# State space stage: squares, coefficients and half of the products on GpSimd beside VectorE's powers

### Which function is being tuned?

```python
dt = jnp.exp(log_dt)
A = -jnp.exp(inv_A_real) + 1j * A_imag
B = B_ri[..., 0] + 1j * B_ri[..., 1]
C = C_ri[..., 0] + 1j * C_ri[..., 1]
dtA = A * dt[:, None]
dA = (1.0 + dtA / 2) / (1.0 - dtA / 2)
C_term = C * B[None]
log_dA = jnp.log(dA)
V = jnp.exp(log_dA[:, :, None] * jnp.arange(L))
K = 2.0 * jnp.einsum('chn,hnl->chl', C_term, V).real
```

### What was edited?

GpSimd squares z six times to z^64, makes the powers of z^64 and the coefficients, and makes the products of two quarters (0 and 1); VectorE makes those of quarters 2 and 3. GpSimd needs only z for this, so it starts when VectorE has copied z from PSUM. The order of the quarters on TensorE, ScalarE and SyncE is 0, 2, 3, 1. The sign of `baim` comes from a negated 2B_im and conjugated powers (`nat[1]` is negated) in place of a negation afterwards. The buffer of zeros now lies in `gim`.

```diff
+        pm = [sb(f"pm{n}", [P, P // 4 * GM]) for n in range(4)]
...
-        zero = sb("v_zero", [P, SEQ // P * D])
+        zero = gim[:].rearrange("p h a c -> p (h a c)")[:, 0:SEQ // P * D]
+        QUARTERS = [(0, "pool", 1), (2, "dve", 1), (3, "dve", 2), (1, "pool", 2)]
+        def products(eng, t, q, scratch):
+            heads = slice(P // 4 * q, P // 4 * (q + 1))
+            shape = [P, P // 4, AN, NB]
+            t1, t2, t3, t4 = (scratch[k][:, 0:AN * NB * P // 4].rearrange("p (h a c) -> p h a c", a=AN, c=NB) for k in range(4))
+            cr, ci = (ct[:, k, heads].unsqueeze(2).to_broadcast(shape) for k in range(2))
+            br, bi = (b[:, heads].unsqueeze(3).to_broadcast(shape) for b in (bare, baim))
+            t.mark(eng.tensor_tensor(t1, br, cr, ALU.mult))
+            t.mark(eng.tensor_tensor(t2, bi, ci, ALU.mult))
+            t.mark(eng.tensor_tensor(t3, br, ci, ALU.mult))
+            t.link(eng.tensor_tensor(t4, bi, cr, ALU.mult))
+            t.mark(eng.tensor_tensor(gre[:, heads], t1, t2, ALU.add))
+            return eng.tensor_tensor(gim[:, heads], t4, t3, ALU.subtract)
...
             def _(pool):
...
+                mark(pool.memset(ure[:, :, 0], 1.0))
+                mark(pool.memset(uim[:, :, 0], 0.0))
+                pool.wait_ge(one_ready, 1)
+                mark(pool.tensor_scalar(b2t[:, 1], b2t[:, 1], -1.0, None, ALU.mult))
+                mark(pool.tensor_scalar(nat[1][:], wim[:, :, 1], -1.0, None, ALU.mult))
+                link(pool.tensor_scalar(nat[0][:], wre[:, :, 1], 1.0, None, ALU.mult))
+                for n in range(6):
+                    a, b = ([nat[2 * (m % 2) + k][:] for k in range(2)] for m in (n, n + 1))
+                    out = (ure[:, :, 1], uim[:, :, 1]) if n == 5 else (b[0], b[1])
+                    t1, t2, t3 = (pm[k][:, 0:P] for k in range(3))
+                    mark(pool.tensor_tensor(t1, a[0], a[0], ALU.mult))
+                    mark(pool.tensor_tensor(t2, a[1], a[1], ALU.mult))
+                    link(pool.tensor_tensor(t3, a[0], a[1], ALU.mult))
+                    mark(pool.tensor_tensor(out[0], t1, t2, ALU.subtract))
+                    link(pool.tensor_tensor(out[1], t3, t3, ALU.add))
+                for j in range(2, AN):
+                    times(ure[:, :, j:j + 1], uim[:, :, j:j + 1], ure[:, :, j - 1:j], uim[:, :, j - 1:j], ure[:, :, 1:2], uim[:, :, 1:2], rows(1))
+                bb = (b2t[:, k].unsqueeze(2).to_broadcast([P, P, AN]) for k in range(2))
+                times(bare[:], baim[:], ure[:], uim[:], *bb, rows(AN))
+                pool.nop().then_inc(ba_ready, 1)
+                pool.wait_ge(ct_ready, 4)
                 pool.wait_ge(zeroed, 16 * NB)
+                for q, maker, nth in QUARTERS:
+                    if maker == "pool":
+                        products(pool, t, q, pm).then_inc(g_pool, 1)
+                        pool.wait_ge(g_pool, nth)
...
-                for q in range(4):
-                    pe.wait_ge(g_ready, q + 1)
+                pe.wait_ge(w_ready, 1)
+                for q, maker, nth in QUARTERS:
+                    pe.wait_ge({"dve": g_ready, "pool": g_pool}[maker], nth)
...
-                mark(v.tensor_copy(ure[:, :, 1], wre[:, :, BN]))
-                link(v.tensor_copy(uim[:, :, 1], wim[:, :, BN]))
-                for j in range(2, AN):
-                    cmul(ure[:, :, j:j + 1], uim[:, :, j:j + 1], ure[:, :, j - 1:j], uim[:, :, j - 1:j], ure[:, :, 1:2], uim[:, :, 1:2])
-                cmul(bare[:], baim[:], ure[:], uim[:], over(b2t[:, 0], AN), over(b2t[:, 1], AN))
-                link(v.tensor_scalar(baim[:], baim[:], -1.0, None, ALU.mult))
+                v.nop().then_inc(w_ready, 1)
                 v.wait_ge(ct_ready, 4)
-                for q in range(4):
...
+                v.wait_ge(ba_ready, 1)
+                for q, maker, nth in QUARTERS:
+                    if maker == "dve":
+                        products(v, t, q, tm).then_inc(g_ready, 1)
+                        v.wait_ge(g_ready, nth)
```

More of the change, by code:

```diff
@@ L117, in vandermonde @@
         stored = sem("v_stored")
-        zero = sb("v_zero", [P, SEQ // P * D])
+        zero = gim[:].rearrange("p h a c -> p (h a c)")[:, 0:SEQ // P * D]
         zero_ready, zeroed = sem("v_zero_ready"), sem("v_zeroed")
+        one_ready, w_ready, ba_ready = sem("v_one_ready"), sem("v_w_ready"), sem("v_ba_ready")
+        pool_dve, g_pool = sem("v_pool"), sem("v_g_pool")
+        QUARTERS = [(0, "pool", 1), (2, "dve", 1), (3, "dve", 2), (1, "pool", 2)]
         id_ready, known, sq_ready = sem("v_id_ready"), sem("v_known"), sem("v_sq_ready")
+        def products(eng, t, q, scratch):
[10 more added lines that the diff above has]
+            return eng.tensor_tensor(gim[:, heads], t4, t3, ALU.subtract)
         with nc.Block() as block:
@@ L140, in _ @@
                 sp.dma_start(br[:], io["br"].unsqueeze(0).to_broadcast([P, NE])).then_inc(loaded, 16)
-                for q in range(4):
-                    sp.wait_ge(bank_out, 2 * (q + 1))
+                for i, (q, _, _) in enumerate(QUARTERS):
+                    sp.wait_ge(bank_out, 2 * (i + 1))
                     for n in (q, q + 4):
@@ L154, in _ @@
                                    pattern=[[-1, P]], channel_multiplier=1).then_inc(id_ready, 1)
-                pool.memset(zero[:], 0.0).then_inc(zero_ready, 1)
+                pool.memset(zero, 0.0).then_inc(zero_ready, 1)
                 pool.wait_ge(zero_ready, 1)
@@ L158, in _, with times @@
                 for b in range(NB):
-                    pool.dma_start(acc2_d[SEQ * b:SEQ * b + SEQ, :].rearrange("(p t) d -> p (t d)", p=P), zero[:]).then_inc(zeroed, 16)
+                    pool.dma_start(acc2_d[SEQ * b:SEQ * b + SEQ, :].rearrange("(p t) d -> p (t d)", p=P), zero).then_inc(zeroed, 16)
+                t = Tally(pool, pool_dve)
+                link, mark = t.link, t.mark
+                def times(ore, oim, ar, ai, br, bi, rows):
+                    t1, t2, t3, t4 = (rows(k) for k in range(4))
+                    mark(pool.tensor_tensor(t1, ar, br, ALU.mult))
+                    mark(pool.tensor_tensor(t2, ai, bi, ALU.mult))
+                    mark(pool.tensor_tensor(t3, ar, bi, ALU.mult))
+                    link(pool.tensor_tensor(t4, ai, br, ALU.mult))
+                    mark(pool.tensor_tensor(ore, t1, t2, ALU.subtract))
+                    link(pool.tensor_tensor(oim, t3, t4, ALU.add))
@@ new lines, in rows @@
+                def rows(n):
+                    return lambda k: pm[k][:, 0:P * n].rearrange("p (h n) -> p h n", n=n)
+                mark(pool.memset(ure[:, :, 0], 1.0))
[4 more added lines that the diff above has]
+                link(pool.tensor_scalar(nat[0][:], wre[:, :, 1], 1.0, None, ALU.mult))
@@ L175, in _ @@
                                    ps[:, 1 + q].rearrange("p (c r h) -> p c r h", c=2, r=2), ACT.Copy).then_inc(ct_ready, 1)
-                for q in range(4):
-                    act.wait_ge(bank_full, q + 1)
+                for i, (q, _, _) in enumerate(QUARTERS):
+                    act.wait_ge(bank_full, i + 1)
                     for n in (q, q + 4):
@@ L246, in _ @@
                 mark(v.memset(wim[:, :, 0], 0.0))
-                mark(v.memset(ure[:, :, 0], 1.0))
-                mark(v.memset(uim[:, :, 0], 0.0))
                 v.wait_ge(tr_z, 1)
@@ L252, in _ @@
                 link(v.tensor_copy(b2t[:], ps[:, 0, 2 * P:4 * P].rearrange("p (r h) -> p r h", r=2)))
+                v.nop().then_inc(one_ready, 1)
                 def cmul(ore, oim, ar, ai, br, bi):
@@ L280, in _ @@
                     link(v.tensor_tensor(wre[:, :, even], square(0, k // 2), square(1, k // 2), ALU.subtract))
-                mark(v.tensor_copy(ure[:, :, 1], wre[:, :, BN]))
-                link(v.tensor_copy(uim[:, :, 1], wim[:, :, BN]))
-                for j in range(2, AN):
-                    cmul(ure[:, :, j:j + 1], uim[:, :, j:j + 1], ure[:, :, j - 1:j], uim[:, :, j - 1:j], ure[:, :, 1:2], uim[:, :, 1:2])
-                cmul(bare[:], baim[:], ure[:], uim[:], over(b2t[:, 0], AN), over(b2t[:, 1], AN))
-                link(v.tensor_scalar(baim[:], baim[:], -1.0, None, ALU.mult))
-                v.wait_ge(ct_ready, 4)
[L289 to L301, removed]
+                v.nop().then_inc(w_ready, 1)
+                v.wait_ge(ct_ready, 4)
+                v.wait_ge(ba_ready, 1)
[3 more added lines that the diff above has]
+                        v.wait_ge(g_ready, nth)
     return kt
```

### Where does the old version spend its time?

One profiled execution on the slowest core, in us unless ns is written; L12 is line 12 of the kernel. 1 busy time (PEld: TensorE's weight loads), 2 busy tenths in 40 slices (PEclk: granted clock), 3 DMA queues, 4 the chain that ended last, 5 costly groups with the idle time before them and its releaser, 6 DMA issues. The chain is left out here.

```text
span 2339.2 us, 58768 instructions
## 1 busy us (share of the span) xinstructions
PE 2050.2 (88%) x21124; PEld 1243.3 (53%) x21125; DVE 1786.0 (76%) x3243; ACT 1072.8 (46%) x2468; POOL 883.5 (38%) x841
## 2 busy tenths in 40 slices
PE   0369999999999999999999999975999479999990
PEld 0234444444444444444444444433888369999980
DVE  8779999999999999999999999990455424444442
ACT  2045556655665655655655565550111124444430
POOL 1015434444444454364264354210134524444440
PEclk9899999999999999999999999997999689999995
DMA  5234445444444543633643544425677368888878
GB/s 157 58 95 113 113 120 122 127 104 122 131 116 105 148 107 96 153 103 100 161 109 100 139 114 109 124 79 192 213 253 250 116 174 210 212 211 213 214 170 327
DMA packets 194707, 343.87 MB, mean 147 GB/s; under 512 B 48576, under 2 KB 127936, under 8 KB 194496
## 3 DMA queue, kind: packets, MB, share of 16 engines
q1 hardware_dynamic: 159936, 289.18, 44.6%
q0 software_dynamic: 20736, 32.91, 7.0%
q10 hardware_dynamic: 13824, 18.88, 2.2%
HBM read 228.00 MB, written 105.02 MB: 142 GB/s over the span
## 5 line engine op out<-in xcount | busy, mean ns | idle before, releaser
L712 ACT ACTIVATE a_prob<-ps_s,a_nmax 128x768 f32<-128x768 f32 x768 | 685.7, 897 | 579.2 <-DVE a_nmax L799 579.2
L799 DVE TENSOR_REDUCE a_nmax<-ps_s 128x1 f32<-128x768 f32 x768 | 694.6, 944 | 48.8 <-PE ps_s L643 43.6
L805 DVE STREAM_TRANSPOSE a_probT<-a_prob 128x768 f32<-128x768 f32 x768 | 700.5, 951 | 1.5 <-PE ps_o L650 1.5
L643 PE MATMUL ps_s<-a_kT,a_qT 64*128 64x384 f32 x3072 | 613.9, 514 | 55.3 <-ACT a_prob L712 51.1
L650 PE MATMUL ps_o<-a_probT,a_vrep 32*64 32x384 f32 x12288 | 561.3, 491 | 6.8 <-DVE a_probT L805 5.0
L643 PEld LDWEIGHTS ps_s<-a_kT,a_qT 64*128 64x128 f32 x3072 | 260.0, 186 | 390.9 <-ACT a_prob L712 274.6
L775 POOL TENSOR_TENSOR a_o<-a_o,a_invrow 128x1536 f32<-128x1536 f32 x32 | 110.1, 3440 | 791.2 <-ACT a_o L720 791.2
L650 PEld LDWEIGHTS ps_o<-a_probT,a_vrep 32*64 32x64 f32 x12288 | 243.8, 132 | 293.6 <-issue 129.9
L469 POOL TENSOR_TENSOR a_prod<-a_raw,a_table 128x384 f32<-128x384 f32 x304 | 294.2, 1002 | 29.0 <-DVE a_qp L474 21.9
L1347 POOL DMA_INDIRECT acc_d<-e_y,e_row_i x104 | 161.6, 1554 | 250.0 <-DVE e_y L1367 246.7
L1290 PE MATMUL ps_eh<-e_xT,e_w 128*128 128x128 f32 x1664 | 204.9, 277 | 0.0
(11 more groups left out here) (210 smaller groups left out, 1309.1 us busy)
## 6 DMA issues: line engine op xcount, KB each, us to landing
e_w<-in_L_ffn_W_dram SPq DMA_DIRECT2D x104, 512.0 KB, 4.2
a_qT<-q_d SPq DMA_DIRECT2D x124, 384.0 KB, 9.1
a_vrep<-v_d SPq DMA_DIRECT2D x128, 192.0 KB, 3.7
a_invrow<-inv_d SPq DMA_DIRECT2D x64, 384.0 KB, 5.2
oT_d<-a_o SPq DMA_DIRECT2D x32, 768.0 KB, 3.2
r_oT<-oT_d SPq DMA_DIRECT2D x64, 384.0 KB, 8.8
q_d<-a_qp SPq DMA_DIRECT2D x31, 768.0 KB, 3.9
e_x<-xs_d SPq DMA_DIRECT2D x104, 132.0 KB
```

The costliest lines, as they stand in the source:

```text
L643: last = pe.matmul(S[:, s % 2, r, 0:HALF], qT[rows, par, 2 * hp + c, P * t:P * t + P], kT[rows, par, :], start=True, stop=True)
L712: act.activation(prob[:, s % RING, :].rearrange("p (r k) -> p r k", r=2), S[:, s % 2, :, 0:HALF], ACT.Exp, bias=nmax[:, s % RING:s % RING ...
L799: v.tensor_reduce(nmax[:, s % RING:s % RING + 1], S[:, s % 2, :, 0:HALF], AX.XY, ALU.max, negate=True).then_inc(max_ready, 1)
L805: v.transpose(turned(par, s), prob[:, s % RING, :]).then_inc(t_ready, 1)
```

### What were the times without the change?

| | |
|---|---|
| time, median of 3 | 2339.94 us (2339.12 to 2344.48) |
| the profiled execution | 2341.01 us, span 2339.2 us |
| busy in the span: TensorE, VectorE, ScalarE, GpSimd | 88%, 76%, 46%, 38% |
| first 100 us: VectorE busy in 0-20, 20-40, 40-60, 60-80, 80-100 | 13.42, 19.38, 19.76, 19.73, 13.03 us |
| the same for GpSimd | 6.46, 0, 0, 0, 0 us |
| the same for TensorE | 4.51, 0, 0, 5.82, 11.27 us |

### What was predicted before the run?

VectorE was taken to bound the stage; mutual exclusion with GpSimd loses 34 us (127 in place of 93), overlapping fixed parts return 12, leaving about 22 us lost: 2362 us, range 2321 to 2376 in 8 of 10 cases.

### Did it help?

New time over old: 1.0088, so slower.

| | before | after |
|---|---|---|
| time, median | 2340.21 us (8 runs) | 2361.59 us (8 runs, 2359.62 to 2362.72) |
| ratio to before | | 1.0088, 95% interval 1.0077 to 1.0099 |
| profiled execution, span | 2341.01, 2339.2 us | 2361.29, 2359.5 us |
| VectorE's powers | 14.91 to 56.22 us | 14.30 to 63.0 us |
| coefficients ready | 64.92 us (VectorE) | 72.7 us (GpSimd) |

The kernel became slower by 21.4 us, 0.9%. The stage itself lost 119.42 - 98.94 = 20.5 us. Behind the stage the two traces keep that distance: the first row maxima of the attention start at 143.58 us before and at 164.44 us after, 20.9 us apart.

The account below looks back on a forecast made before the run.

Parts of the forecast that it names:

- VectorE sets the pace of the stage, and what the stage loses goes into the total whole: Stage of powers, coefficients and products: VectorE never idle from 14.91 to 93.13 us, so its gain or loss reaches the total.
- the exclusion: In the stage: two-input instructions of VectorE and GpSimd don't run at once, as 170 ns became 918 ns beside GpSimd.
- If the engines exclude each other the work adds up, and the last product comes at 127 us: End of products: 14.9 + 41.3 + 28 + 14.1 + 28 = 127 us in place of 93, 34 us lost.
- 2.12 ns an element and 0.19 us fixed: GpSimd's instruction time, from 1.00 us for 384 elements and 3.44 us for 1536; 28 us each for coefficients and products.
- The fixed parts overlap, 0.19 us for each of 63 GpSimd instructions, 12 us: GpSimd's work beside VectorE: fixed parts run alongside, 12 us in 63 instructions, leaving about 22 of 34 us lost.
- The forecast loss of 22 us: Whole stage: 34 us lost by exclusion less 12 us of overlapping fixed parts, about 22 us, giving 2362 us.
- an oversized term (5.8 us): Last product of the stage: its delay carried the whole forecast loss of about 22 us.
- a missing one (4.3 us): TensorE's rest, last product to ScalarE's last copy: 5.8 us before the change, with no growth forecast.
- The strongest way to the other side, free running and 2323 us: In the stage: two-input VectorE instructions run beside GpSimd, 17 us gained; chance of faster by over 0.3% was 0.28.
- Its end for TensorE, near 82 us: End of the stage if both engines run freely: TensorE finishes near 82 us in place of 99.

### Why was the prediction right?

Main cause: VectorE's instruction with two inputs in SBUF and GpSimd's two-input instruction exclude each other but for 0.2 to 0.3 us of each, so work moved from VectorE to GpSimd is still done in turn with VectorE's, at GpSimd's slower pace. The numbers that show it: with GpSimd working beside it, VectorE's product instruction took 2.97 us, and 1.22 us once one of its inputs came from PSUM; GpSimd's went from 2.93 to 1.95 us at the same time. The kernel went from 2340.21 to 2361.59 us.

- "VectorE sets the pace of the stage, and what the stage loses goes into the total whole" held: the stage lost 20.5 us, the kernel 21.4.
- The forecast took the exclusion from a one-input VectorE instruction of 6 elements, which took 170 ns alone and 918 beside GpSimd's 1.0 us instruction, and carried it over to two-input ones. It held for them, but the step was a guess: the small instruction has no second SBUF input, so what makes it wait is not the cause found here, and no run shows what is. The Trainium skill, SBUF — State Buffer, section "Who interferes with whom", says that the second SBUF input of a VectorE instruction comes through a read interface shared with GpSimd; the kernel with one VectorE input in PSUM agrees with it (1.22 us in place of 2.97).
- "If the engines exclude each other the work adds up, and the last product comes at 127 us" was 3.5 us too much. With the same work done one engine after the other, the last product came at 123.47 us. The term that was off is GpSimd's pace: by 2.12 ns an element and 0.19 us fixed the products should have taken 28 us, and took 24.9 alone. Additions took 2.34 us as reckoned (2.36), multiplications 1.95: the rows it was reckoned from had plain inputs, and those of the products' multiplications are broadcast.
- "The fixed parts overlap, 0.19 us for each of 63 GpSimd instructions, 12 us" came out in the sum, 13.1 us, and not quite in its parts: 11 of the 63 ran with nothing beside them, and the other 52 saved 0.25 us each. The last product came at 109.29 us.
- The forecast loss of 22 us was to come from that last product alone, with TensorE's rest as before. The last product lost only 16.2 us, and TensorE's rest, from the last product to ScalarE's last copy, grew from 5.8 to 10.1 us, which the forecast had put at no change: VectorE and GpSimd take turns, so their second quarters end 2.2 us apart and two quarters of matmuls are left. So the total fits to a few tenths of a us by luck: the mechanism and the sign were right, but an oversized term (5.8 us) and a missing one (4.3 us) nearly cancel.
- Of the two halves, the coefficients alone on GpSimd cost 8.0 us (2350.03 us) and the products alone 11.9 us (2353.90 us). The first half looks the cheaper one to move, as VectorE is relieved of 8.7 us and keeps its powers. But GpSimd's coefficients, 27.7 us alone, were still not ready when the powers ended at 63.0 us: as the engines alternate instruction by instruction, a GpSimd instruction of 128 elements (0.40 us alone) waited for one of VectorE's of 2048 (2.3 us) each time. VectorE then stood idle for 9.9 us, and its powers had taken 7.4 us more.
- The strongest way to the other side, free running and 2323 us, needs both engines at their lone pace, 12.4 us for a quarter on GpSimd and 7.1 on VectorE; side by side the quarters took 18.2 and 18.1 us on GpSimd, 16.1 and 18.1 on VectorE. Its end for TensorE, near 82 us, was also some 2 us early: with the products ready, TensorE and ScalarE took 6.9 to 7.2 us for each further quarter, which from 57 us gives about 84.

### What carries over to other kernels?

Before work goes from VectorE to GpSimd, look at what runs on VectorE meanwhile: two-input instructions with both inputs in SBUF take turns with GpSimd's two-input ones, so the sum of both sets the time and GpSimd's slower pace makes it longer. One input of VectorE's in PSUM freed both engines here, and beside the attention's reductions from PSUM and transposes GpSimd's two-input instructions kept one time, 984 to 1032 ns each. One input is no promise, though: scalar instructions of VectorE on 6 elements took 918 ns there in place of 170. When two engines alternate, the one with many small instructions falls behind. Where both have the same number of like instructions, they finish almost together, and the engine that waits for them has the work of both still ahead of it.

### What did the runs show of the hardware that was not expected?

- Who comes first has the shared path for a whole instruction, then they alternate strictly: the first GpSimd product took 1.95 us where it started 0.02 us ahead of VectorE, and 2.95 us where it started 0.08 us behind. A small part is outside the exclusion: a pair of multiplications came every 2.90 us, and alone they come every 1.91 and 1.14 us, 3.05 together.
- GpSimd's instructions with one input take turns with VectorE's two-input ones too, by the few there are: beside VectorE's first powers GpSimd's sign change of 128 elements took 0.79 us against 0.56 alone, and VectorE's instructions beside it up to 0.70 us against 0.38. Beside GpSimd's memsets, which read nothing, VectorE's first two-input instruction kept its 0.38 us.
- GpSimd's two-input time depends on the operands: on 1024 elements 1.95 us for multiplications whose inputs are both broadcast along a dimension, 2.34 us for additions of two plain tiles; on 512 elements, with one of the two inputs broadcast, 1.09 us, and 1.26 for the additions. It is not the operation alone: in the attention, multiplications of plain tiles took as long as additions and subtractions of them, 1.00 us on 384 elements, and a plain multiplication of 1536 took 3.44 us. That leaves how the inputs are laid out; the same multiplication with and without broadcast was not run. The Trainium skill, GPSIMD Engine Reference, section "3.1 Elementwise — side-by-side cycle accounting", gives a ratio of 1.96 to VectorE for an fp32 add of 2048 elements; here it is 2.34 to 1.22 us, 1.92, for 1024, and 1.6 for the multiplications.
- TensorE's granted clock stayed at one level through its idle time from 20 to 72 us, 1.00 in the kernel before and 0.50 in the kernel after, though TensorE had done the same transposes before it in both; of the four other kernels measured it was 1.00 there in one (the products alone on GpSimd) and 0.50 in three. With the products alone on GpSimd, the last two quarters ran at 0.50 (1.2 GHz) and took 14.3 us, against 12.3 us in the kernel after, where the clock rose to 1.00 (2.4 GHz) halfway. What decides the level was not found.
